# L1's table updates: P's last part on VectorE, one block late, with rings of six blocks

## What was changed

P's third part is no longer made on GpSimd: VectorE subtracts the second part from the remainder and writes the result as bf16, behind the remainder of the next block. GpSimd keeps one cast for each block. The rings have six blocks (the PSUM banks stay four), their tiles are allocated for each update, and SyncE's store waits for VectorE's new step. VectorE's wait for a ring slot goes, since ScalarE's covers it.

```diff
+RB = 6
...
-            q_out = sb("q_out", [P, 4, HID], F32, st)
-            p_out = sb("p_out", [P, 4, 3, HID], BF16, st)
-            left = sb("left", [P, 4, HID], F32, st)
-            grown = sb("grown", [P, 2, 512], F32, st)
...
-            pq_out = [sem(f"pq_out{i}") for i in range(4)]
-            pq_n = [0] * 4
+            pq_out = [sem(f"pq_out{i}") for i in range(RB)]
+            pq_n = [0] * RB
...
             def update(layer):
-
-
+                nx = layer + 1
+                with ExitStack() as sy:
+                    grown = sb(f"grown{nx}", [P, 2, 512], F32, sy)
+                    q_out = sb(f"q_out{nx}", [P, RB, HID], F32, sy)
+                    p_out = sb(f"p_out{nx}", [P, RB, 3, HID], BF16, sy)
+                    left = sb(f"left{nx}", [P, RB, HID], F32, sy)
+                    update_block(layer, grown, q_out, p_out, left)
+
+            def update_block(layer, grown, q_out, p_out, left):
...
                         def leave(b):
                             act.wait_ge(u_pq.sem, s_pq + b + 1)
-                            if pq_n[b % 4] + 32 * (b // 4) > 0:
-                                act.wait_ge(pq_out[b % 4], pq_n[b % 4] + 32 * (b // 4))
-                            act.activation(p_out[:, b % 4, 0, :], pq_bank(b)[:, 0:HID], ACT.Copy)
-                            act.activation(q_out[:, b % 4, :], pq_bank(b)[:, HID:2 * HID], ACT.Copy).then_inc(u_hi.sem, 1)
+                            if pq_n[b % RB] + 32 * (b // RB) > 0:
+                                act.wait_ge(pq_out[b % RB], pq_n[b % RB] + 32 * (b // RB))
+                            act.activation(p_out[:, b % RB, 0, :], pq_bank(b)[:, 0:HID], ACT.Copy)
+                            act.activation(q_out[:, b % RB, :], pq_bank(b)[:, HID:2 * HID], ACT.Copy).then_inc(u_hi.sem, 1)
...
                         def rest(b):
                             dve.wait_ge(u_hi.sem, s_hi + b + 1)
-                            if b >= 4:
-                                dve.wait_ge(u_split.sem, s_split + b - 3)
-                            dve.tensor_tensor(left[:, b % 4, :], pq_bank(b)[:, 0:HID], p_out[:, b % 4, 0, :], ALU.subtract).then_inc(u_rest.sem, 1)
+                            dve.tensor_tensor(left[:, b % RB, :], pq_bank(b)[:, 0:HID], p_out[:, b % RB, 0, :], ALU.subtract).then_inc(u_rest.sem, 1)
+
+                        def low(b):
+                            dve.wait_ge(u_split.sem, s_split + b + 1)
+                            dve.tensor_tensor(p_out[:, b % RB, 2, :], left[:, b % RB, :], p_out[:, b % RB, 1, :], ALU.subtract).then_inc(u_low.sem, 1)
 
                         for c in range(nc_ + 2):
                             if not first and 1 <= c <= nc_:
@@ -2045,6 +2051,10 @@
                             if not last and c >= 2:
                                 for b in chunk_blocks(c - 2):
                                     rest(b)
+                                    if b >= 1:
+                                        low(b - 1)
+                        if not last:
+                            low(NB - 1)
...
                             for b in range(NB):
-                                r, p3 = left[:, b % 4, :], p_out[:, b % 4, :, :]
                                 pool.wait_ge(u_rest.sem, s_rest + b + 1)
-                                p_chain(pool, pool.tensor_copy(p3[:, 1, :], r))
-                                p_chain(pool, pool.tensor_tensor(r, r, p3[:, 1, :], ALU.subtract))
-                                pool.tensor_copy(p3[:, 2, :], r).then_inc(u_split.sem, 1)
+                                pool.tensor_copy(p_out[:, b % RB, 1, :], left[:, b % RB, :]).then_inc(u_split.sem, 1)
...
-                                sp.wait_ge(u_split.sem, s_split + b + 1)
-                                sp.dma_start(p_tab[b * P:(b + 1) * P, :], p_out[:, b % 4, :, :].rearrange("p q f -> p (q f)")).then_inc(pq_out[b % 4], 16)
-                                sp.dma_start(q_tab[b * P:(b + 1) * P, :], q_out[:, b % 4, :]).then_inc(pq_out[b % 4], 16)
-                            for h in range(4):
-                                sp.wait_ge(pq_out[h], pq_n[h] + 32 * len(range(h, NB, 4)))
+                                sp.wait_ge(u_low.sem, s_low + b + 1)
+                                sp.dma_start(p_tab[b * P:(b + 1) * P, :], p_out[:, b % RB, :, :].rearrange("p q f -> p (q f)")).then_inc(pq_out[b % RB], 16)
+                                sp.dma_start(q_tab[b * P:(b + 1) * P, :], q_out[:, b % RB, :]).then_inc(pq_out[b % RB], 16)
+                            for h in range(RB):
+                                sp.wait_ge(pq_out[h], pq_n[h] + 32 * len(range(h, NB, RB)))
```

More of the change, by code:

```diff
@@ L1915, in gnn_kernel @@
             turn_block(x, FIN, xT)
-            u_sum_v, u_sum_a, u_one, u_mid, u_two, u_new, u_pq, u_hi, u_rest, u_split = (
-                Signal("u_" + n) for n in ("sum_v", "sum_a", "one", "mid", "two", "new", "pq", "hi", "rest", "split"))
+            u_sum_v, u_sum_a, u_one, u_mid, u_two, u_new, u_pq, u_hi, u_rest, u_split, u_low = (
+                Signal("u_" + n) for n in ("sum_v", "sum_a", "one", "mid", "two", "new", "pq", "hi", "rest", "split", "low"))
             def chunk_blocks(c):
@@ L1929, in update @@
                 s_two, s_new = (u.base(0 if first else nc_) for u in (u_two, u_new))
-                s_pq, s_hi, s_rest, s_split = (u.base(0 if last else NB) for u in (u_pq, u_hi, u_rest, u_split))
+                s_pq, s_hi, s_rest, s_split, s_low = (u.base(0 if last else NB) for u in (u_pq, u_hi, u_rest, u_split, u_low))
                 def one_bank(c):
@@ L2075, in _ @@
                             for b in range(NB):
-                                sp.wait_ge(u_split.sem, s_split + b + 1)
-                                sp.dma_start(p_tab[b * P:(b + 1) * P, :], p_out[:, b % 4, :, :].rearrange("p q f -> p (q f)")).then_inc(pq_out[b % 4], 16)
-                                sp.dma_start(q_tab[b * P:(b + 1) * P, :], q_out[:, b % 4, :]).then_inc(pq_out[b % 4], 16)
-                            for h in range(4):
-                                sp.wait_ge(pq_out[h], pq_n[h] + 32 * len(range(h, NB, 4)))
+                                sp.wait_ge(u_low.sem, s_low + b + 1)
[3 more added lines that the diff above has]
+                                sp.wait_ge(pq_out[h], pq_n[h] + 32 * len(range(h, NB, RB)))
                 if not last:
-                    for h in range(4):
-                        pq_n[h] += 32 * len(range(h, NB, 4))
+                    for h in range(RB):
+                        pq_n[h] += 32 * len(range(h, NB, RB))
             update(-1)
```

## The computation

```python
h = h @ emb_w + emb_b
for i in range(L):                                   # L = 4, hidden width 128
    ef = jnp.concatenate([h[row], h[col], edge_attr], axis=1)
    ef = jax.nn.silu(ef @ edge_w1[i] + edge_b1[i])
    ef = jax.nn.silu(ef @ edge_w2[i] + edge_b2[i])
    ef = ef * edge_mask
    agg = jax.ops.segment_sum(ef, row, num_segments=n)
    nf = jnp.concatenate([h, agg], axis=1)
    nf = jax.nn.silu(nf @ node_w1[i] + node_b1[i])
    nf = nf @ node_w2[i] + node_b2[i]
    h = (h + nf) * node_mask
out = (h @ out_w + out_b) * node_mask
```

## The kernel as it stood

| | |
|---|---|
| time, median of 3 runs | 8004.01 us |
| profiled execution, its own time / its span | 7998.07 us / 7996.4 us |
| busy PE / DVE / ACT / POOL | 77% / 64% / 36% / 62% of the span |
| granted TensorE clock, mean | 0.787 of full speed |
| first update's table blocks | about 2258 to 2293 us |
| last update with tables, first cast on GpSimd to last store of P issued | 4698.5 to 4728.2 us |

### Its profile

How to read it: one execution, slowest core, us unless ns; L and a number is a source line. 1 busy time by engine, 2 the same in 40 slices (tenths; PEclk the granted TensorE clock), 3 DMA queues, 4 the chain that set the end, 5 groups by cost and what they waited for, 6 DMA issues and landing times. The chain is left out here.

```text
span 7996.4 us, 238474 instructions
## 1 busy us (share of the span) xinstructions
PE 6183.2 (77%) x57068; PEld 5478.6 (69%) x57127; DVE 5140.8 (64%) x15271; ACT 2898.1 (36%) x8539; POOL 4935.0 (62%) x7127
## 2 busy tenths in 40 slices
PE   2222214776789998999999999999966667888998
PEld 1111112555569997999799979996765557887998
DVE  6333326877757776777677767775322227998998
ACT  3222211544534443444344434443333332223554
POOL 3777762756557776777677767774777773223554
PEclk7555556555579999999999999998555558999999
DMA  5000003434359997999799979995200002322322
GB/s 162 11 3 3 3 26 91 121 96 121 116 166 252 251 251 199 251 251 250 199 252 251 250 199 252 251 251 144 67 7 7 7 7 55 82 82 54 73 72 58
DMA packets 1386562, 1047.92 MB, mean 131 GB/s; under 512 B 512236, under 2 KB 1255946, under 8 KB 1385536
## 3 DMA queue, kind: packets, MB, share of 16 engines
q1 hardware_dynamic: 1010810, 713.02, 32.7%
q0 software_dynamic: 125312, 160.83, 8.9%
q10 hardware_dynamic: 250308, 172.51, 8.0%
HBM read 979.40 MB, written 73.99 MB: 132 GB/s over the span
## 5 line engine op out<-in xcount | busy, mean ns | idle before, releaser
L1653 POOL DMA_INDIRECT qg<-q_tab,qidx x2240 | 2128.2, 950 | 884.4 <-issue 644.1
L1194 PE MATMUL ps<-rhs_i,ohi 128*128 128x128 f32 (+2 forms) x8640 | 1214.9, 266 | 209.8 <-issue 197.2
L1194 PEld LDWEIGHTS ps<-rhs_i,ohi 128*128 128x128 f32 (+1 forms) x8640 | 999.8, 162 | 341.2 <-issue 281.3
L1788 ACT ACTIVATE h<-h 128x384 f32<-128x384 f32 x1120 | 586.6, 524 | 1655.8 <-DVE rim L1830 1434.0
L1160 POOL COPY near<-x 128x48 bf16 x2160 | 676.3, 351 | 773.0 <-PE ps L1183 434.4
L1826 DVE TENSOR_TENSOR h<-ps,b 128x384 f32<-128x384 f32 x1120 | 624.6, 558 | 803.6 <-PE ps L1735 704.0
L1345 POOL DMA_INDIRECT got_m<-y_tab,idx_m x832 | 831.4, 999 | 328.5 <-issue 248.4
L1735 PE MATMUL ps<-ohm,h 128*128 128x128 f32 x6720 | 1024.0, 289 | 0.8 <-issue 0.8
L408 POOL DMA_INDIRECT list_by_src<-ring,rpos x808 | 783.3, 969 | 333.9 <-issue 254.3
L1850 DVE TENSOR_SCALAR ohm<-iota_row,loc_p,w_p 128x128 f32<-128x128 f32 x3360 | 963.2, 365 | 0.0
L1726 PE MATMUL ps<-w,h 128*128 128x128 f32 x6720 | 936.7, 276 | 3.1 <-DVE rim L1830 3.1
(11 more groups left out here) (468 smaller groups left out, 9660.9 us busy)
## 6 DMA issues: line engine op xcount, KB each, us to landing
pb<-p_tab ACTq DMA_DIRECT2D x1680, 96.0 KB
pb<-p_tab SPq DMA_DIRECT2D x1680, 96.0 KB
places<-place_by_turn SPq DMA_DIRECT2D x280, 384.0 KB
places_i<-place_by_meeting SPq DMA_DIRECT2D x360, 256.0 KB, 3.3
places_i<-place_by_meeting SPq DMA_DIRECT2D x720, 128.0 KB, 2.9
qb<-q_tab SPq DMA_DIRECT2D x1400, 64.0 KB
nears<-near_by_turn SPq DMA_DIRECT2D x280, 128.0 KB
qg<-q_tab,qidx POOLq DMA_INDIRECT x2240
```

The costliest lines, as they stand in the source:

```text
L1194: m = pe.matmul(ps[:, bass.ds(to[j], width)], ohi[:, h, j, :], rhs[:, h, j, 0:width], start=False, stop=True, skip_group_check=True)
L1653: pool.indirect_dma_start(qg[:, h, j, :], None, q_tab, IndirectOffsetOnAxis(ap=qidx[:, h, j:j + 1], axis=0)).then_inc(m_got[h], 16)
```

## A guess before measuring

GpSimd was taken to pace the four table-writing updates, at 1.19 us a block in the last. Gains of 3 x 4.8 + 4.5 = about 19 us of 8004 gave 7985 us, range 7968 to 8001.

## Timing with the edit

About level: a run takes 0.2% less time than it did.

| | before | after |
|---|---|---|
| time, median of 15 runs each | 7996.29 us (7991.89 to 8008.54) | 7980.10 us (7977.32 to 7992.33) |
| profiled execution, its own time / its span | 7998.07 / 7996.4 us | 7990.65 / 7988.9 us |
| busy DVE / POOL | 5140.8 / 4935.0 us | 5163.1 / 4869.8 us |

The ratio of the times is 0.998, with a 95% interval of 0.9973 to 0.9987: the change brings 16 us, between 10 and 22. The traced execution of the changed kernel is the second slowest of the 15. It was 19.8 us ahead where the last update ends (the next edge layer's first load of the tables at 4711.77 us against 4731.57) and needed 12.4 us more for the rest, which the change doesn't touch. So sizes are read from the updates, not from the two spans.

What follows compares the result with a forecast made beforehand.

Steps and rivals of the forecast that it cites:

- GpSimd was the bound: In the four table-writing updates, after the first block leaves: GpSimd sets the pace, 1.19 us a block in the last.
- TensorE's 4.7 us and ScalarE's 10.3 us of waiting: Last update with tables: TensorE waits 4.7 us for VectorE's remainders, ScalarE 10.3 us for ring slots whose stores haven't landed.
- The order of the next bounds: After GpSimd: TensorE brings four blocks per 4.3 us mid-update; SyncE, 0.86 us for P and Q, paces the last blocks.
- the backlog: Each update: the gain is what has queued up by its end, taken as TensorE's lost time of 4.7 us.
- The first update: Update before the edge layers: less matmul work but lower clock, GpSimd starts about 4 us late; gain 4.5 us.
- The three later updates: Updates behind layers 0 to 2: a gain of 4.8 us in each, with the last blocks paced by SyncE.
- VectorE bore the work without a price: In the updates: VectorE's second subtraction costs at most 0.29 us; it needs about 0.6 us a block beside growing hT.
- The way to a slower time: Late subtraction and GpSimd's cast stretch by half a microsecond a block: some 25 us lost, 8030 us; slower given 0.04.

## Afterwards

### Why the forecast held, and where it was off

The forecast was 7985 us, 19 us below the time before, in a range of 7968 to 8001; measured were 7980.1 us and a gain of 16 us. **The main cause of the gain: GpSimd's three operations for each block (1.11 to 1.18 us from store to store on average) paced the writing of the tables. With one cast left, SyncE's two store issues pace the first update and the last half of each later one, at 0.95 us a block, and TensorE the blocks before, at 4.3 us for four.** The four updates' stretches from first to last store sum to 102.0 us instead of 113.8; the stretches in front of the first store are 0.5 us shorter each, as the first block too has one GpSimd step instead of three.

**GpSimd was the bound, as forecast.** Inside an update it stood for a remainder only three times in 100 blocks before the change, for 0.8 us in sum; afterwards it stood for more than half of them. With stores in pairs, rings of eight and GpSimd's three steps kept, the kernel took 7998.7 us beside 8004.1 for the one before, hardly better; with the step on VectorE and otherwise the same it took 7966.8 us. TensorE's 4.7 us and ScalarE's 10.3 us of waiting in the last update were named as signs of it, and fell to 1.8 and 4.4 us.

**The order of the next bounds was right: TensorE in the middle of an update, SyncE at its end, but dearer, 0.95 us a block and not 0.86.** The forecast had TensorE bring four blocks in 4.3 us. It was so before and after: a group of four takes it 4.30 us in both traces. Before, GpSimd needed about 4.9 us for them and fell behind, and the backlog was paid at the end, as the forecast says. For SyncE it took 0.86 us from three issues of the old trace, where one gap was 0.39 us. With a real backlog every gap is 0.475 us, P or Q. With one more issue a block (same bytes) the time rose by 38.1 us over the change's, and with Q's stores issued by ScalarE it came to 7963.9 us beside 8004.1: where TensorE doesn't pace the changed kernel's updates, SyncE's issues do.

**The first update: 4.5 us forecast, 2.5 in the trace.** This is the term that was off. The forecast used SyncE's pace only for the last blocks, while here it holds throughout: 24.5 spaces at 0.95 us are 23.3 us of a stretch of 25.26. But 1.8 us of the rest is one issue that took 2.21 us instead of 0.43, and without it the gain would be 4.3 us, close to the forecast. The changed kernel's second trace has a long issue (1.94 us) at the same place, so it isn't chance of one run; what it is stays open.

**The three later updates: 4.8 us each forecast, 4.2, 3.9 and 5.0 in the trace.** In sum 13.1 against 14.4. The forecast counted TensorE's 4.7 us of waiting in the last update as the gain. It got 2.9 of them back there (1.8 are left), with 0.5 us in front of the first store that the forecast doesn't have: 3.4. So the 5.0 of that update comes near the forecast by luck. It holds 1.7 us that aren't the change's: the update's first 8 us ran at a granted clock of 1.00, which is 2.4 GHz, instead of 0.78, a mean of that level and 1.2 GHz. Views of the two traces by stretch, the last update of the kernel before and then two of the changed one; the columns are the stretch and its length, busy us (and count) of PE, PEld, DVE, ACT, POOL, then the granted clock, the DMA share and GB/s:

```profile
4687.10:4695.00 7.90, 7.09 (x13) 3.11 (x14) 2.75 (x6) 2.95 (x5) 0.00 (x0) 0.78 0.68 168
```

```profile
3864.70:3872.00 7.30, 6.46 (x11) 2.79 (x12) 2.15 (x5) 2.95 (x5) 0.00 (x0) 0.77 0.68 178
4672.30:4680.00 7.70, 6.88 (x16) 3.15 (x17) 3.43 (x6) 3.52 (x6) 0.00 (x0) 1.00 0.61 173
```

In other traces of both kernels this start of a later update is 1.7 us longer or shorter in the same way (one short one of three in the old kernel's second trace, three of three in the changed kernel's), so it is noise of some 5 us in the whole program at most.

**VectorE bore the work without a price, as forecast.** Its new step took 283 ns in the median, 344 at most, and GpSimd's cast 295 beside 293 before (in the last update 330 on average beside 298). The way to a slower time, both engines stretching each other by half a microsecond a block, did not come true (half a microsecond on a hundred blocks would be 50 us, 31 after the forecast's gain, and not its 25); with the new step done twice the time from first to last store stayed the same, 101.8 us in sum. That GpSimd's subtraction stretches beside VectorE's work was right, and taking it away is a part of the gain: it cost 0.3 to 0.5 us in one block of four (1.63 us from store to store instead of 1.10) while VectorE grew hT.

**What the forecast didn't see: the halves don't add.** Rings of six alone brought 1.9 us of the 11.8, the new step with rings of four 2.2, and neither showed in the time (ratios 0.9996 and 0.9994, both intervals hold 1). With the new step and rings of four ScalarE still waits 52.5 us in all for stored slots (52.9 before, 20.3 with six): the loop from a store back to its slot's next one is then the limit in GpSimd's place. The late step is worth 2 to 3 us in each of the three later updates: without the delay VectorE stands some 0.4 us for the cast in every block.

### What to carry to other kernels

When an engine that paces a pipeline is relieved, count what the next ones cost for a block with a backlog, the queue that issues the DMAs among them, and check the depth of the ring against the loop from a store back to its slot's next store. Here 1.18 us gave way to 0.95 to 1.08, not to the 0.3 that the relieved engine has left; moving Q's stores to ScalarE, or storing two blocks at once with rings of eight, brought 31 to 40 us in all by the medians where the change brought 14 to 16.

Measure such a stretch in the trace itself, from first to last store, when the whole program's time wanders by more than the change is worth.

### What the runs showed of the hardware

- A store's issue on SyncE takes 0.475 us of the queue when issues follow without a gap, the same for 32, 64 and 96 KB of single blocks; in stores of two blocks, 0.49 to 0.58 us.
- In about half of the updates with single-block stores (19 of the 36 where SyncE issues them all) one issue takes 1.0 to 2.2 us instead of 0.43; in both traces of the changed kernel it was the 37th of the 50 in the first update (2.21 and 1.94 us). In the four traces with paired stores it was 2 issues of 416 (1.05 and 1.31 us). What it is stays open; in the changed kernel's first trace such issues took 3.8 us more than ordinary ones.
- GpSimd's 128x128 f32 subtraction takes 0.43 us, and 0.74 to 0.96 us where VectorE grows hT beside it in the second update; its cast beside VectorE's new step takes 0.38 us at most instead of 0.29.
- TensorE's granted clock over the first 8 us of a later update is 0.78 in some updates and 1.00 in others of one and the same program, and shifts the time to its first store by 1.7 us. In the 7 us before the update it was 1.00 in all twelve that the two traces of either kernel hold. What decides it wasn't found.
